# Two small reorderings in an eight-core fused kernel: a bias chunk in the opening, a block's statistics near the end

## What was changed

Before, `bias_products(FC - 3, FC - 2)`, chunk 5, stood ahead of the warm-up matmul and of the transposes of xhat, and chunks 6 and 7 behind them. Now chunks 5 and 6 stand ahead and chunk 7 behind. And the statistics of x1 of the last block, which DVE took after low part and add of chunk 2 of block 2, are now taken after those of chunk 1, behind `variance_g`.

```diff
--- before.py
+++ after.py
@@ -56,7 +56,7 @@
 SIGNS_AT = {(0, 3): (0, 0), (0, 7): (0, 1), (1, 1): (1, 0), (1, 4): (1, 1)}
 X0_BY_VECTOR, XHAT_BY_VECTOR = 2, 3
 
-STATZ_FIRST_AT, STATZ_LAST_AT, STAT1_LAST_AT = 1, 0, 2
+STATZ_FIRST_AT, STATZ_LAST_AT, STAT1_LAST_AT = 1, 0, 1
 X2T_SECOND_AT, X2T_LOW_AT = {1: 3, 2: 7}, {1: 3, 2: 5}
 VARIANCE_AT, CENTRE_AT, OUT_AT = 1, 2, {2: (3, 3), 3: (3,)}
 OUT_FIRST_AT = (1, 2)
@@ -1575,7 +1575,7 @@
                 bias_products(1 + 2 * m, 1 + 2 * (m + 1))
                 pe.wait_ge(hs_ready, m + 1)
                 gates_by_high(1, m)
-            bias_products(FC - 3, FC - 2)
+            bias_products(FC - 3, FC - 1)
             keep_warm(WARM_XHAT)
             pe.wait_ge(xhat_first, 1)
             pe.wait_ge(xhat_ready, 1)
@@ -1584,7 +1584,7 @@
                 gates_by_low(1, m)
             pe.wait_ge(sums_w2, 1)
             over_partitions(w2_sums, sq_sum[:, S_W2:S_LNB + 1], totals_w2)
-            bias_products(FC - 2, FC)
+            bias_products(FC - 1, FC)
 
             for k in range(BLOCKS):
                 step(k)
```

## The computation

```python
x = layernorm(x)                      # no scale, no bias
sig = sigmoid(x @ W_ret + b_ret)      # 256 x 256
xi[s] = 0.5 * sig[s] + 0.5 * xi[s-1]  # a scan along the sequence
h = layernorm(x + xi) * ln1_scale + ln1_bias
ffn = gelu(h @ W1 + b1) @ W2 + b2     # 256 -> 1024 -> 256
x1 = x_in + layernorm(h + ffn) * ln2_scale + ln2_bias
u = gelu(layernorm(x1) @ ternary(W_fc).T)        # 256 -> 1024
out = x1 + (layernorm(u) * ln_w + ln_b) @ ternary(W_proj).T
```

## Where the time went without the edit

| | |
|---|---|
| median of 3 executions | 201.71 us (201.55 to 202.98) |
| the profiled execution | 201.55 us |
| span of the slowest core in the profile | 199.6 us |
| spans of the 8 cores | 198.9 to 199.6 us |
| granted clock, medians of the two dies | 0.989 and 0.991 |
| PE busy | 188.4 us (94%) |
| POOL busy | 166.1 us (83%) |
| DVE busy | 158.3 us (79%) |
| ACT busy | 142.0 us (71%) |

### Profiler output for the unedited kernel

The page is one execution under the profiler, slowest core; times in us unless marked ns, Lnnn a source line. Parts: engine busy times, 40 slices in busy tenths (PEclk is TensorE's granted clock), DMA queues, the critical chain, the costliest instruction groups (busy, mean ns, idle before and its releaser), DMA issues.

```text
span 199.6 us, 3626 instructions; the slowest of 8 cores (198.9 to 199.6 us)
## 1 busy us (share of the span) xinstructions
PE 188.4 (94%) x1299; PEld 129.6 (65%) x1299; DVE 158.3 (79%) x375; ACT 142.0 (71%) x225; POOL 166.1 (83%) x200
## 2 busy tenths in 40 slices
PE   7599999999999999999999999999999999999980
PEld 2247765779556686677656786667676686666760
DVE  0888969986999998996795938936399669987993
ACT  2156989995698477997466535757599998797910
POOL 3427779989878899878999999899969996989872
PEclk9999999999999999999999999999999999999996
DMA  4399940300001200000000000110000000300113
GB/s 135 97 307 310 252 142 0 106 6 0 0 3 33 72 3 2 0 0 3 0 0 3 0 0 0 56 53 0 2 5 2 0 3 0 105 0 3 53 43 115
DMA packets 7569, 9.54 MB, mean 48 GB/s; under 512 B 512, under 2 KB 6912, under 8 KB 7552
## 3 DMA queue, kind: packets, MB, share of 16 engines
q1 hardware_dynamic: 7120, 9.05, 14.8%
q10 hardware_dynamic: 432, 0.28, 0.5%
HBM read 7.22 MB, written 2.10 MB: 47 GB/s over the span
## 4 chain that ended last, share of the span: by engine, by line
PE 71%; DVE 14%; POOL 7%; issue 3%; DMA 2%; ACT 0%; DVEq 0%; POOLq 0%
PE ring L1280 29%; PE acc L1280 28%; POOL work L470 4%; PE front L1242 4%; PE front L1280 3%; PE front L1410 2%; DMA x_in<-x_dram 2%; PE front L1327 2%; DVE g2T_lo L1074 2%; DVE x0T_lo L989 1%; DVE work L1060 1%; DVE y L1049 1%; POOL x L394 1%; DVE acc L1034 1%; DVE front L1034 1%
## 5 line engine op out<-in xcount | busy, mean ns | idle before, releaser
L714 ACT ACTIVATE ring<-ring,b_full,w_scale 128x512 f32<-128x512 f32 x32 | 24.0, 749 | 20.0 <-PE ring L1280 19.9
L470 POOL TENSOR_TENSOR work<-work,square 128x512 f32<-128x512 f32 x26 | 32.9, 1268 | 4.5 <-ACT square L703 2.3
L1280 PE MATMUL acc<-w_hi,g1T_lo 128*128 128x256 f16 x128 | 34.9, 273 | 0.0
L1280 PE MATMUL acc<-w_lo,g1T_hi 128*128 128x256 f16 x128 | 34.9, 273 | 0.0
L1280 PE MATMUL acc<-w_hi,g1T_hi 128*128 128x256 f16 x128 | 34.9, 273 | 0.0
L1156 DVE SCALAR_TENSOR_TENSOR g1T_lo<-ring,part_inv,g1T_hi 128x512 f16<-128x512 f32 x32 | 23.5, 738 | 10.6 <-ACT g1T_hi L718 10.6
L1074 DVE SCALAR_TENSOR_TENSOR g2T_lo<-ring,gate_col,g2T_hi 128x512 f16<-128x512 f32 x32 | 23.8, 745 | 4.2 <-ACT square L703 2.9
L1280 PE MATMUL ring<-xhT_hi,w_lo 128*128 128x512 f16 x64 | 24.2, 379 | 0.0
L1280 PE MATMUL ring<-xhT_hi,w_hi 128*128 128x512 f16 x64 | 24.2, 379 | 0.0
L681 ACT ACTIVATE ring<-ring 128x512 f32<-128x512 f32 x32 | 19.1, 596 | 5.5 <-PE ring L1280 5.5
L750 ACT ACTIVATE g2T_hi<-ring,gate_col 128x512 f16<-128x512 f32 x32 | 22.0, 687 | 1.1
(11 more groups left out here) (245 smaller groups left out, 474.2 us busy)
## 6 DMA issues: line engine op xcount, KB each, us to landing
x_in<-x_dram SPq DMA_DIRECT2D x3, 512.0 KB, 5.6
out_dram<-y SPq DMA_DIRECT2D x6, 256.0 KB, 2.2
w_raw<-L_attn_W_dram SPq DMA_DIRECT2D x2, 512.0 KB, 8.0
x<-L_attn_W_dram SPq DMA_DIRECT2D x1, 1024.0 KB, 12.8
wfc_raw<-L_ffn_W_fc_dram SPq DMA_DIRECT2D x1, 1024.0 KB, 9.9
wproj_raw<-L_ffn_W_proj_dram SPq DMA_DIRECT2D x2, 512.0 KB, 11.9
rows<-rows_dram SPq DMA_DIRECT2D x1, 640.0 KB, 10.4
x_in<-x_dram SPq DMA_DIRECT2D x2, 256.0 KB, 4.3
```

What stands on the lines that cost most here:

```text
L470: pool.tensor_tensor(total, total, square[:, square_home(b, c)], ALU.add).then_inc(sq_added, 1)
L714: act.activation(g[:], g[:], ACT.Gelu_apprx_tanh, bias=b1_full[:, c:c + 1], scale=w1_scale[:, 0:1]).then_inc(gelu1, 1)
L1280: mm = pe.matmul(dst, lhsT, rhs, start=first and n == 0, stop=last and n == len(parts) - 1, **kw)
```

## On the chip

About level: a run takes 0.32% less time than it did.

The changed kernel takes 201.02 us (median; 201.73 us for the kernel before in the same rounds). The ratio is 0.9968, 95% interval 0.9952 to 0.9983: 0.65 us less (0.0032 x 201.73), between 0.34 and 0.97 us. The medians are over all executions; the ratios and intervals leave out those in which the cores of one die ran slower, so the medians differ by 0.71 us and the ratio gives 0.65. The forecast was 201.4 us and 0.3 us less: the time lies in the range, the gain is about twice what was forecast.

What follows compares the result with a forecast made beforehand. The prediction took PE's waits for xhat and DVE's scan to bound the opening, and PE's wait for POOL's last add, then PE's own order, the end: -0.36 + 0 to 0.1, about -0.3 us, giving 201.4 us, range 200.8 to 202.0.

Steps and rivals of the forecast that it cites:

- The end stage: Near the end, statistics one chunk earlier let POOL run 1.2 us earlier; 0.36 us, PE's wait for the last add, is gained.
- The delayed low part of chunk 2: In block 2, chunk 2's low part comes 1.7 us later, costing nothing if PE, using it three chunks on, is still behind.
- the case against it: Block 2's ring bank and second layer held back: PE loses 0.3 to 0.6 us; with transposes 0.1 us later, about 202.1 us.
- The opening: Around xhat's transposes, the moved chunk fills PE's idle; its 0.5 us lead is lost at DVE's scan: 0 to +0.1 us.

## Afterwards

### Why the gain was about twice the forecast, step by step

**The main cause.** Two things were moved: one of the eight chunks of the bias product, ahead of PE's transposes of xhat in the opening, and DVE's x1 statistics of the last block, one chunk earlier near the end. The gain comes from the earlier statistics, not from the bias chunk. With the statistics moved alone the kernel took 201.0 us, ratio 0.9964 to the kernel before (0.9951 to 0.9978); with the bias chunk moved alone 201.66 us, ratio 0.9998 (0.9981 to 1.0015). The chain is: statistics on DVE, x2 (the layer norm of x1) on POOL, seven adds of squares on POOL, PE's totals, DVE's `mean_sq` (there is one for each of blocks 1 to 3, DVE's first use of a block's totals), and DVE nearly full from there to the end. The distance from the first `mean_sq` to the second fell from 18.02 to 17.43 us (medians of 8 cores that agree within 0.06 us), and that from the second to the third stayed at 11.96 or 11.97 us.

**The end stage: right in its mechanism, one term mis-sized.** The forecast said that POOL would run 1.2 us earlier, that only PE's wait for the last add could be won, and that PE's own order bounds the rest. POOL came 1.12 us earlier and PE stopped waiting for it. The term was put at 0.36 us and measured 0.59 us. The 0.36 us was the idle time that the profile prints ahead of the totals at 180.38. It counts from the modelled end of the four matmuls that start at 178.99 and show 1.03 us. But with nothing to wait for, PE starts the totals 0.86 us behind them (179.18 to 180.04 after), not 1.03. So the real wait was 180.38 - 178.99 - 0.86 = 0.53 us. The Trainium skill, "Perfetto Trace Analysis", section "Tensor Engine Instruction (MATMUL, LD_WEIGHTS)", says that the end time of a matmul is an estimate of the profiler and no observation. No run here tests the end itself; what the trace shows is that a group drawn as 1.03 us lets the next start after 0.86 us. Another 0.07 us is in the totals themselves: from their start to the second `mean_sq` it is 1.06 us where PE waited (181.44 - 180.38) and 0.99 us where it did not (181.03 - 180.04). The two give 0.60 us, against 0.59 measured.

**How far it goes.** In the changed kernel the wait is gone and POOL has slack. With one added POOL operation of 0.84 us ahead of the adds, that stretch was 0.32 us longer (17.75 us; the kernel took 201.34 us), and with two it was 1.15 us longer (18.58 us; 202.11 us, 0.2% slower than before). That fits 0.53 us of slack in both. So POOL's 1.12 us gave a gain of 0.59 us. By the same reading, adds that come earlier still would bring nothing here; that was not tried.

**The delayed low part of chunk 2: right.** With the statistics ahead of it, the low part that DVE makes of chunk 2 starts 1.74 us later (forecast 1.7). The forecast said that this costs nothing; the case against it was that a PSUM ring bank would be held back and PE lose 0.3 to 0.6 us. DVE starts the centring 3.06 us after the first `mean_sq` in both kernels, no wait of PE's that the profile prints between there and the totals grew by more than 0.02 us, and PE comes to the matmuls ahead of the totals after 15.58 us instead of 15.57.

**The opening: right in what it brings, off in its sign.** The forecast said that the chunk fills PE's wait for xhat (the normalised input of the first layer), delays the transposes by up to 0.1 us, and that PE's lead is lost at the wait for the scan: 0 to 0.1 us lost. The transposes were not delayed at all (1.31 us after xhat's first operation in both). The 0.41 us of idle ahead of them that the forecast set against the chunk was again counted from a matmul's modelled end: the warm-up matmul starts 0.78 us ahead of the transposes before and 0.34 us after, so the whole chunk fitted in, and PE's weight load still waited 0.26 us for xhat. The lead was 0.45 us at the first layer (forecast 0.5); the wait at the scan grew from 0.20 to 0.55 us (forecast 0.7). PE still goes on 0.05 us sooner, because the scan comes 0.05 us sooner, also with the bias chunk moved alone (11.17 against 11.22 us). The traces show where: of DVE's two operations that make the low part of W2, the second starts 9.13 or 9.14 us after xhat in all six kernels and takes 1.43 us in the four with the chunk moved, 1.49 or 1.50 us in the two without; the scan follows 2.03 and 2.08 us behind its start. POOL's two multiplications of W1 beside it are shorter too (2.79 us instead of 2.86). Why both are was not tried. The times cannot show a difference of this size.

### What to carry to other kernels

The idle time that the profile prints ahead of a matmul group can understate the wait (0.36 us printed, 0.53 real): take the distance between starts, less the distance that the same rows have where nothing waits. Work on an engine off the critical path is worth only what the path waits for it, here 0.59 of 1.12 us; read the slack on the other side before giving it more. A lead that a busy engine gains ahead of a wait for another engine's chain is lost at that wait (here 0.45 us, of which none was left beyond the 0.05 us by which the scan came sooner), so ask what releases the next wait first.

### What the runs showed of the hardware

On POOL the added tensor_scalar with one arithmetic operation (128x256, float32, by a constant) took 0.86 us, two of them 1.70 us, while x2's tensor_scalar with two arithmetic operations in one instruction, of the same size, takes about 0.54 us (four in 2.17 us). The kernel's own one-operation form agrees, in the timeline after:

```profile
29.96 2.79 POOL L402 TENSOR_SCALAR y<-w_raw,w_inv 128x256 f32<-128x256 f32 x2
...
36.83 0.84 POOL L451 TENSOR_SCALAR rows<-rows 128x256 f32<-128x256 f32 x1
...
167.43 2.17 POOL L394 TENSOR_SCALAR x<-w_raw,neg_mean,rstd 128x256 f32<-128x256 f32 x4
```

L451 multiplies by a constant and L402 by a column; L394 adds one column and multiplies by another. The first row's two take 2.79 us, more than 0.85 each, while DVE is at work too. The two forms differ in their operands as well as in the count of operations, and which of these makes the form with more arithmetic the shorter one was not tried.

Where the code between two rows is the same, their distance repeats to 0.06 us over the 8 cores of a kernel and to 0.01 us from kernel to kernel (the median from the second to the third `mean_sq`, in six kernels), while the intervals of the ratios are 0.25 to 0.34% wide (0.5 to 0.7 us). What moved by 0.05 us can be read from the starts in a trace, and not from these times.
